# Ids turned one body later, weights spread in one transfer, logits between the id products, and an aligned TensorE loop

## The edit

- `turn_items` runs in body g+1 for group g, after the first 7 lookup chunks and the pooling. ScalarE's copies of the turned ids move with it, and so does the first hidden block (after chunk 13 instead of chunk 5); the other hidden blocks, the logits, ScalarE's copies and VectorE's weights are placed anew around it.
- Pooling stands after 7 lookup chunks instead of 3. VectorE's `select_lanes` for a group stands one body later, after one-hot chunk 12.
- The lanes are laid out in another order; the softmax weights go to them in one transfer from SBUF to SBUF, without the DRAM tensor between.
- The logits of block i-1 stand between the two halves of the id products of block i.

```diff
--- before.py
+++ after.py
     cat_turned = nc.dram_tensor("cat_turned", (GROUPS, LQ * P), f16, kind="Internal").ap()
-    weights_turned = nc.dram_tensor("weights_turned", (GROUPS, P * LQ), f32, kind="Internal").ap()
     ctx = ExitStack()
...
         prob_ready = sem("prob_ready")
-        prob_stored = sem("prob_stored")
         lane_w_loaded = sem("lane_w_loaded")
...
-        def groups(eng, body):
+        def groups(eng, body, head_slot=None):
...
                 body(g, g % 2, g // 2)
-            with nc.Fori(PEEL // 2, GROUPS // 2 - 1, engines=[eng.engine], hint_back_edge=True) as t:
+            with nc.Fori(PEEL // 2, GROUPS // 2 - 1, engines=[eng.engine], hint_back_edge=True,
+                         head_slot=head_slot) as t:
                 body(2 * t, 0, t)
...
-                by_lane = weights_turned[bass.ds(n, 1), :].rearrange("a (r q b l) -> r b (a q) l", r=STRIPS, q=SQ, b=COLS)
                 sp.wait_ge(prob_ready, n + 1)
                 sp.nop(nofuse=True)
-                for r in range(STRIPS):
-                    sp.dma_start(by_lane[r], prob[r * LANES:r * LANES + COLS, :, :].rearrange("b s l -> b (s l)")
-                                 .rearrange("b (q l) -> b q l", l=LQ)).then_inc(prob_stored, 16)
                 if not (isinstance(n, int) and n == 0):
...
                     sp.nop(nofuse=True)
-                sp.wait_ge(prob_stored, 16 * STRIPS * (n + 1))
-                sp.nop(nofuse=True)
-                sp.dma_start(lane_w[:, :], weights_turned[bass.ds(n, 1), :].rearrange("a (p l) -> (a p) l", l=LQ)
-                             ).then_inc(lane_w_loaded, 16)
+                sp.dma_start(lane_w[:, :], prob[0::SQ, :, :].rearrange("b s l -> b (s l)")).then_inc(lane_w_loaded, 16)
...
                     s = slice(r * D_CAT, (r + 1) * D_CAT)
-                    nc.tensor.matmul(columns(r, lo, end), w_cat[s, i, :], catT[v][s, i::COLS, lo:end],
+                    nc.tensor.matmul(columns(r, lo, end), w_cat[s, i, :], catT[v][s, i * SQ:(i + 1) * SQ, lo:end],
                                      start=True, stop=stop)
...
                 return nc.tensor.matmul(columns(r, lo + h * n, lo + (h + 1) * n), w_id[s, COLS * r + i, :],
-                                        turned_ids[s, r * LANES + i:(r + 1) * LANES:COLS, :], start=False, stop=stop)
+                                        turned_ids[s, r * LANES + i * SQ:r * LANES + (i + 1) * SQ, :], start=False, stop=stop)
...
                         add_ids(i, r + 1, 1, idT, 0, HALF, False).then_inc(half_added, 1)
+                    if i:
+                        add_logits(i - 1)
                     for r in (0, 2):
...
-                    if last_one:
+                    if first:
                         return
-                    if not first:
-                        pe.wait_ge(hid_ready, GB * g)
+                    if not second:
+                        pe.wait_ge(hid_ready, GB * b)
                         pe.nop(nofuse=True)
-                    pe.wait_ge(items_ready, g + 1)
+                    pe.wait_ge(items_ready, b + 1)
                     pe.nop(nofuse=True)
-                    needed = pe.value_load(steps_needed[u][0:1, 0:1])
-                    pe.reg_mov(reach[u], 0)
+                    needed = pe.value_load(steps_needed[v][0:1, 0:1])
+                    pe.reg_mov(reach[v], 0)
                     for f, (i0, n) in enumerate(HEAD_FILLS):
-                        turn_pairs(u, f, i0, n).then_inc(tp_put, 1)
+                        turn_pairs(v, f, i0, n).then_inc(tp_put, 1)
                     site = f"rest_items{len(turn_sites)}"
...
                     nc.switch_bb(site + "_done")
-                    turn_sites.append((site, nc.cur_bb.parent, u))
+                    turn_sites.append((site, nc.cur_bb.parent, v))
                     pe.sem_inc(rest_put, NR)
...
-                lookups(0, 3)
+                lookups(0, 7)
                 if not first and not second:
                     pool_rows(g - 2, u)
-                lookups(3, 5)
+                turn_items()
+                lookups(7, 9)
                 if not first and not second:
                     gather_pooled(g - 2)
-                hidden(0)
-                lookups(5, 7)
+                lookups(9, 12)
                 if not last_one and not final:
                     turn_indices(g + 1)
-                lookups(7, 8)
+                lookups(12, 13)
+                hidden(0)
+                lookups(13, 14)
                 hidden(1)
-                add_logits(0)
-                lookups(8, 11)
+                lookups(14, 16)
                 hidden(2)
-                add_logits(1)
-                lookups(11, 14)
+                lookups(16, 18)
                 hidden(3)
-                add_logits(2)
-                lookups(14, 17)
+                lookups(18, 21)
                 add_logits(3)
-                lookups(17, NCH)
-                turn_items()
+                lookups(21, NCH)
...
-            groups(pe, body)
+
+            groups(pe, body, {pe.engine: 0})
...
                     if not second:
-                        act.wait_ge(prob_stored, 16 * STRIPS * b)
+                        act.wait_ge(lane_w_loaded, 16 * b)
                     act.activation(prob[:, :, :].rearrange("b s l -> b (s l)"), lp[:, 0:ROW], ACT.Identity,
...
-                def keep_items(put, fills, count, f0, dst):
-
-                    for f, (i0, n) in enumerate(fills):
-                        act.wait_ge(put, count * g + f + 1)
+                def keep_items(put, fills, count, f0, dst, lo, hi):
+
+                    if first:
+                        return
+                    for f in range(lo, hi):
+                        i0, n = fills[f]
+                        act.wait_ge(put, count * b + f + 1)
                         act.activation(dst[:, :, i0:i0 + n], fill_of(f0 + f)[:, 0:n, :].rearrange("p i x -> p x i"),
...
                     keep_sums(g - 2)
+                keep_items(tp_put, HEAD_FILLS, NF, 0, idT, 0, NF)
+                keep_items(rest_put, REST_FILLS, NR, NF, restT, 0, 2)
+                if not first and not second:
                     keep_pooled(g - 2)
-                keep_hidden(0)
+                keep_items(rest_put, REST_FILLS, NR, NF, restT, 2, NR)
+                keep_block(0)
                 if not last_one and not final:
                     keep_cats(g + 1)
-                keep_block(0)
+                keep_hidden(0)
                 keep_hidden(1)
                 keep_hidden(2)
+                keep_block(1)
                 keep_hidden(3)
-                keep_block(1)
                 softmax()
...
                 keep_block(3)
-                if not last_one:
-                    keep_items(tp_put, HEAD_FILLS, NF, 0, idT)
-                    keep_items(rest_put, REST_FILLS, NR, NF, restT)
                 if last_one:
...
                 if not (isinstance(n, int) and n < 2):
-                    dve.wait_ge(rest_put, NR * (n - 1))
+                    dve.wait_ge(items_ready, n - 1)
                 V.tensor_scalar(idx[u][:, :], key_hi[:, :], -1.0, float(N_ID - 1), ALU.mult, ALU.add).then_inc(idx_ready, 1)
...
             link(V.memset(w2_cols[:, :, :], 0.0))
-            V.tensor_copy(w2_cols[:, :, :].rearrange("d a b -> d (a b)")[:, 0::LANES + 1],
+            V.tensor_copy(w2_cols[:, :, :].rearrange("d a b -> d (a b)")[:, 0::LANES + SQ],
                           w2[:, :].to_broadcast([D, COLS]))
...
             dve.wait_ge(consts_made, 2)
-            by_row = ident[:, :].rearrange("p (r s q i) -> p s r i q", r=STRIPS, s=SEQS, q=QUARTERS)
+            by_row = ident[:, :].rearrange("p (r i s q) -> p s r i q", r=STRIPS, s=SEQS, q=QUARTERS)
             for s in range(SEQS):
...
-                def select_lanes():
-
-                    dve.wait_ge(lane_w_loaded, 16 * (b + 1))
-                    if not second:
-                        dve.wait_ge(chunk_pooled, NC * b)
+                def select_lanes(n):
+
+                    dve.wait_ge(lane_w_loaded, 16 * (n + 1))
+                    if not (isinstance(n, int) and n == 0):
+                        dve.wait_ge(chunk_pooled, NC * n)
                     m = SEQS * GB
...
                     move_cats(b, v, NBLK - 1)
+                    select_lanes(g - 2)
                     find_max()
                     invert_sums()
-                    select_lanes()
+                    select_lanes(b)
                     return
...
                     move_cats(b, v, NBLK - 1)
+                if not first and not second:
+                    select_lanes(g - 2)
                 make_onehot(g, u, t, 12, 16)
...
                     decode_ids(g + 1, v)
-                make_onehot(g, u, t, 16, 20)
+                make_onehot(g, u, t, 16, 24)
+                move_cats(g, u, 0)
+                make_onehot(g, u, t, 24, 28)
                 make_weights(0)
-                make_onehot(g, u, t, 20, 24)
```

(11 more changed lines are left out.)

## The program it belongs to

```python
B, L = 2048, 200
user = emb_user[user_id]
cand = concat([emb_item_id[cand_item_id], emb_item_cat[cand_item_cat]], -1)
seq  = concat([emb_item_id[seq_item_id],  emb_item_cat[seq_item_cat]],  -1)   # exp and ipv, [B, L, 96]

def _attention_pool(seq, tgt, w1, b1, w2, b2):
    t = broadcast_to(tgt[:, None, :], seq.shape)
    h = relu(concat([seq, t, seq - t, seq * t], -1) @ w1 + b1)
    w = softmax(h @ w2 + b2, axis=1)
    return sum(w * seq, axis=1)

x = concat([num_feat1, num_feat2, user, cand, exp_out, ipv_out], 1)
h = relu(bn(x @ fc1_w + fc1_b)); h = relu(bn(h @ fc2_w + fc2_b))
return sigmoid(h @ fc3_w + fc3_b - log(1 / score - 1))
```

## Where the time went without the edit

| | |
|---|---|
| time, median of 3 runs | 5064.6 us (5059.44 to 5065.04) |
| time of the profiled execution | 5057.14 us |
| its span | 5055.3 us |
| TensorE busy | 4456.0 us (88%) |
| VectorE busy | 4017.8 us (79%) |
| GpSimd busy | 2604.0 us (52%) |
| ScalarE busy | 2215.0 us (44%) |
| mean granted TensorE clock | 0.946 |
| DMA, mean over the span | 63 GB/s |
| indirect gathers in the groups | 2488 |

### Profiler output for the unedited kernel

How to read it: one execution, slowest core, us unless ns; L and a number is a source line. 1 busy time by engine, 2 the same in 40 slices (tenths; PEclk the granted TensorE clock), 3 DMA queues, 4 the chain that set the end, 5 groups by cost and what they waited for, 6 DMA issues and landing times.

```text
span 5055.3 us, 230399 instructions
## 1 busy us (share of the span) xinstructions
PE 4456.0 (88%) x85146; PEld 3048.3 (60%) x85146; DVE 4017.8 (79%) x11705; ACT 2215.0 (44%) x4766; POOL 2604.0 (52%) x2592
## 2 busy tenths in 40 slices
PE   5988899899888988988998989898989898898887
PEld 2665666666666656666666666566666565666564
DVE  6877888888887878788888888788888787888781
ACT  2444444444444444444444444444444444444443
POOL 5555455455455445555545555554555555555552
PEclk9999999999999999999999999999999999999998
DMA  3233333223223333332322332332333333233322
GB/s 63 61 74 61 61 73 63 60 70 65 60 62 73 61 60 62 75 61 61 75 61 61 75 61 66 70 61 60 75 61 61 68 68 61 61 75 61 61 60 11
DMA packets 187872, 320.92 MB, mean 63 GB/s; under 512 B 129799, under 2 KB 130633, under 8 KB 170697
## 3 DMA queue, kind: packets, MB, share of 16 engines
q0 software_dynamic: 81152, 82.74, 17.0%
q1 hardware_dynamic: 105931, 225.43, 13.0%
HBM read 303.03 MB, written 4.92 MB: 61 GB/s over the span
## 4 chain that ended last, share of the span: by engine, by line
PE 32%; POOL 24%; issue 18%; DMA 10%; DVE 8%; POOLq 4%; ACT 2%; SPq 1%; DVEq 1%; ACTq 0%
POOL rows L409 24%; PE cp L603 9%; DMA rows<-in_emb_item_id,idx 7%; PE hb L569 5%; PE lp L671 5%; PE hb L564 4%; PE hb L545 4%; PE lp L650 3%; POOLq L485 2%; DMA lane_w<-weights_turned 2%; DVE lane_sel L1125 2%; DVE onehot L1081 2%; ACT hid L830 2%; DMA weights_turned<-prob 1%; DVE w_id L1106 1%
## 5 line engine op out<-in xcount | busy, mean ns | idle before, releaser
L409 POOL DMA_INDIRECT rows<-in_emb_item_id,idx x2488 | 2537.3, 1020 | 2341.2 <-PE lp L671 1580.3
L1081 DVE TENSOR_SCALAR onehot<-cat_of,table_row 128x1536 bf16<-128x1536 f16 (+1 forms) x4096 | 2490.7, 647 | 718.9 <-PE cp L603 690.9
L603 PE MATMUL cp<-onehot,cat_parts 128*32 128x384 bf16 x49152 | 2347.6, 339 | 13.4 <-DVE rows L1096 8.2
L603 PEld LDWEIGHTS cp<-onehot,cat_parts 128*32 128x32 bf16 x49152 | 1489.2, 98 | 824.2 <-issue 337.6
L830 ACT ACTIVATE hid<-hb,poolT 96x400 f32<-96x400 f32 x2048 | 1040.6, 585 | 1016.3 <-PE hb L569 1016.3
L569 PE MATMUL hb<-seq_area,w_id 64*96 64x96 f32 x8192 | 634.4, 268 | 0.3 <-issue 0.3
L569 PEld LDWEIGHTS hb<-seq_area,w_id 64*96 64x96 f32 x8192 | 484.2, 159 | 197.4 <-issue 131.7
L545 PE MATMUL hb<-ident,rows 128*128 128x128 f32 x1536 | 270.3, 345 | 317.8 <-POOLq L485 309.3
L671 PE MATMUL lp<-rows,lane_sel 128*32 128x96 f32 x12800 | 371.6, 281 | 176.2 <-DVE lane_sel L1125 176.0
L1106 DVE SCALAR_TENSOR_TENSOR w_id<-prod_id,candT,wseq_id 128x96 f32<-128x96 f32 x2048 | 511.2, 306 | 0.0
L564 PE MATMUL hb<-seq_area,w_cat 32*96 32x208 f32 (+1 forms) x8192 | 479.8, 347 | 28.1 <-ACT hid L830 24.6
(11 more groups left out here) (114 smaller groups left out, 1801.0 us busy)
## 6 DMA issues: line engine op xcount, KB each, us to landing
cat_of<-cat_turned SPq DMA_DIRECT2D x128, 1600.0 KB
rows<-in_emb_item_id,idx POOLq DMA_INDIRECT x2488
weights_turned<-prob SPq DMA_DIRECT2D x512, 6.2 KB
idx_raw<-in_seq_item_id SPq DMA_DIRECT2D x128, 25.0 KB, 1.7
idx_raw<-in_seq_item_cat SPq DMA_DIRECT2D x128, 25.0 KB, 1.8
lane_w<-weights_turned SPq DMA_DIRECT2D x128, 25.0 KB, 1.8
cat_turned<-cat SPq DMA_DIRECT2D x128, 12.5 KB
rows<-in_emb_item_id,idx_fixed POOLq DMA_INDIRECT x16
```

The lines of the kernel that those rows point to most:

```text
L409: return pool.indirect_dma_start(out=dst, out_offset=None, in_=table, in_offset=bass.IndirectOffsetOnAxis(ap=at, axis=0))
L603: last = nc.tensor.matmul(cp[m % 2][s, 0:w * LANES], cat_parts[:, c, k, :], onehot[m % 2][:, c, 0:w * P].rearrange("p (l x) -> p l x", x=P ...
L1081: V.tensor_scalar(onehot[m % 2][:, c, 0:w * P], cat_of[u][:, a * P:(a + w) * P], table_row[:, c:c + 1], None, ALU.is_equal).then_inc(oneho ...
```

## Measured

The edit cost 21.1% of the run time.

| | before | after |
|---|---|---|
| time, median | 5064.8 us (5059.4 to 5075.8, 4 runs) | 6135.0 us (6130.1 to 6142.0, 4 runs) |
| ratio | | 1.2111, 95% interval 1.2087 to 1.2134 |
| span of the profiled run | 5055.3 us | 6132.4 us |
| TensorE busy | 4456.0 us | 4732.7 us |
| VectorE busy | 4017.8 us | 4010.9 us |

The account below looks back on a forecast made before the run. TensorE, busy 88% of the span, was taken to bound the kernel. Waits and slow stretches (309 + 176 + 209 = 694 us) go, the late selection gives back 260: 5065 - 694 + 260 = 4631, predicted 4630 us, range 4470 to 4810.

Parts of the forecast that it names:

- the path to pooling: From fourth logits to pooling: 11.7 us left against 9.7 us of lookups, so the selection comes about 2 us late.
- the dropped transfer: Between fourth logits and pooling: one transfer instead of two takes out about 3.0 us of the 14.7 us.
- VectorE's order shifts too: VectorE's program: its changed order was named beside the late selection's 260 us, with no size of its own.
- the late selection: Before pooling: about 2 us late, 3.4 us with slow pooling, in six groups of ten, giving back 260 us.
- The gathers' wait: TensorE before the id transposes: 309.3 us in 83 waits, expected to go nearly completely with the later turn.
- counted as nothing: Logits between the id products, and the aligned loop: no cost, since neither place shows a wait.
- The slow stretches: TensorE matmuls behind stalls: 1.5 us lost for each of 139 stalls, 209 us to be saved.
- The way to slower that was named: Head of each body: VectorE behind late weights, one-hots late, TensorE stalls over 5 us every group, near 5090 us; slower 0.04.

## Review

### Why the prediction was wrong

**The main cause.** VectorE makes the lane selection one body later, behind decoding, four one-hot chunks and a transpose, and TensorE can't pool without it. With that one move undone the changed kernel took 5422.9 instead of 6135.0 us (one time): 712 of the 1070 us. The other way round, the move alone made the kernel before slower by 6.3% (ratio 1.0626), 316 us. So it is a cause by itself, and more than half of what it costs here it costs only together with the other parts of the change. The wait for the selection rose from 176.0 us in 56 groups to 603.2 us in all 128.

**The failing step: the path to pooling was timed by its transfers.** The prediction took the 14.7 us between the fourth logits and pooling, took off 3.0 us for the dropped transfer, and held 11.7 us against 9.7 us of lookups. The changed trace has 16.0 us. The 3.0 us weren't there to be saved: VectorE was busy with its own program for nearly all of the transfer's time and stood idle for it only 0.79 us in the group that was read, 80.4 us in the whole run. In the changed kernel the weights landed near 2565.6 us, and VectorE reached the selection at 2572.49 us, since 3.2 us of other work (2569.26 to 2572.49) had been put ahead of it; without that work it would still have been VectorE, at 2569.26, and not the transfer. The diff says so in one line, and its durations were in the trace of before. The prediction named "VectorE's order shifts too" and gave it no price. It sized the late selection at 2 us of wait and 1.5 us of slow pooling in six groups of ten, 260 us; measured were 603.2 us of wait, on average 4.7 us in each of the 128 groups, and 534.2 instead of 371.6 us of pooling matmuls.

**The gathers' wait.** Turning a group's ids behind the next pooling was to free the loop of the gathers. That was right: 309.3 us of waits became none. But the sum took this wait and the selection's as two separate losses. In the kernel before there were 83 waits for gathers and 56 for the selection in 128 groups, mostly in different groups, and most groups had one or the other. A reading that no run of the late turn alone tests is that the loop from pooling to pooling was nearly as long as the gathers' wait let it be, so that removing that wait could give little; and the turn itself moved into the loop.

**Logits between the id products, "counted as nothing".** Wrong in this change: with them moved back out the changed kernel took 5827.6 us, 307 us less. They had covered ScalarE's relu between two hidden blocks: with the logits back out TensorE's waits for the hidden activations fell from 456.6 + 68.3 to 246.4 + 1.3 us. In the change two chunks lie between most of the blocks (one before the second), which cover about 1.1 us of the roughly 2.3 us that the next block waits for. In the kernel before, where it is three chunks, the same move brought the waits too, 270.4 instead of 25.9 us, and yet changed the time by only 0.17%: the waits for gathers and selection fell by 148 us, and the matmuls took 107 us less. So the move cost nothing there because other waits and the matmuls got shorter, and not because nothing waited. That the hidden blocks moved closer together stood in the diff and in no term of the sum.

**The slow stretches.** 209 us were to be saved with the stalls. Instead the same matmuls took 277 us longer, for the waits became longer and stood in every group. In one of them: 4.7 us of idling, then pooling at a granted clock of 0.50, the lower of the two levels (1.2 and 2.4 GHz). With the selection moved back the wait was 1.4 us, the clock stayed at 1.00, and in the whole run busy time fell by 294 us, 230 of them in pooling. The Trainium skill, "TensorE: Matmul & The Clock Gate", in its Part 1 on the clock gate says that the throttled state is the default and activity lifts it; the traces agree, with 0.50 behind the long wait and 1.00 behind the short one.

**The way to slower that was named.** The prediction gave slower 4 chances in 100, and named as the way there VectorE standing in order behind late weights at the head of each body, its one-hots falling behind TensorE's lookups, near 5090 us. VectorE's order was indeed the cause, and a wait close to 5 us did stand in every group. But the weights weren't late, since VectorE waited for them once in the whole run, and it wasn't mainly one-hots that TensorE lacked: it waited 95.8 us for them and 603.2 us for the selection. The price left out the slow clock and the waits inside the hidden blocks.

**What stays open.** With selection and logits moved back, the late turn left, the kernel took 5179.7 us, 2.6% over the 5047.5 us that the kernel before took on the same chip; how that splits between the transposes in the loop, the packed blocks and VectorE's new order was not isolated. Nor were the single transfer, the new lanes and the aligned loop tried alone. With TensorE's and ScalarE's old order and the rest of the change in place the kernel took 5793.9 us. That VectorE's weights of two hidden blocks, which then lie behind the last logits, are much of that is read from a timeline, not from a run of its own.

### What to carry to other kernels

When a change moves one engine's step to another place in its program, write down the whole loop that passes through it and sum, engine by engine, all that then stands ahead of the step in program order; a shorter transfer brings nothing if the engine that takes its data up arrives later than the data. If two waits take turns in a loop, removing one mostly shows the other. Matmuls that look movable may be the cover for another engine's latency: count what is left between producer and consumer before moving them.

### What the runs showed of the hardware

The cost of idling on TensorE depends on more than its total. With nothing changed but the logits, which stood between the two halves of the id products, the kernel before took 5070.0 instead of 5057.7 us. It had more separate waits in its loop (three of about 0.65 us in most groups), and yet its mean granted clock was higher, 0.981 against 0.946, and its matmuls took 107 us less. A wait of about 2.5 us ahead of pooling was followed by a clock of 1.00 there (stretch in us, its length, busy us and instructions of PE, PEld, DVE, ACT and POOL, granted clock, DMA share, GB/s):

```profile
2540.50:2543.00 2.50, 0.03 (x4) 0.01 (x1) 2.23 (x6) 1.71 (x4) 0.00 (x0) 1.00 0.12 21
2543.00:2545.30 2.30, 2.27 (x106) 2.30 (x110) 2.30 (x6) 0.00 (x0) 0.80 (x1) 1.00 0.03 7
```

while in the kernel before one of 2.19 us ahead of the transposes was followed by 0.56:

```profile
2572.70:2574.89 2.19, 0.01 (x2) 0.03 (x1) 2.19 (x8) 0.53 (x1) 0.00 (x0) 1.00 0.04 6
2574.89:2577.40 2.51, 2.51 (x16) 2.18 (x20) 2.20 (x8) 1.37 (x2) 0.00 (x0) 0.56 0.08 17
```

So the length of a single wait did not decide whether the clock fell. The same place in all groups bears it out: of the waits of 2.5 to 3.0 us ahead of pooling, the five of the kernel before were all followed by a mean clock of 0.57 to 0.63 over the pooling, and with the logits inside 27 of 38 by 1.00. What made the difference no run isolates.
